# Graph attention with residual LayerNorm: the closing stage regrouped, with row sums on VectorE alone and the turn inside the next block's matmuls

### What is the reference?

```python
def gnn(x, adj, W, b_W, a_vec, b_a):          # D = 128, N = 8192
    h = x @ W.T + b_W
    a1, a2 = (a_vec[:D_OUT], a_vec[D_OUT:])
    e = (h @ a1)[:, None] + (h @ a2)[None, :] + b_a[0]
    e = jnp.where(e > 0, e, 0.2 * e)
    scores = jnp.where(adjacency_matrix > 0, e, jnp.float32(NEG_INF))
    attention = jax.nn.softmax(scores, axis=1)
    return attention @ h
x = _layernorm(x + gnn(x, adj, ...), axis=-1)
```

### Which lines change?

ScalarE no longer scales. VectorE makes the row sums of a block in three steps, each reading PSUM: the negative sums times their factor, plus the positive high parts, plus the positive low parts. The turn of block b-1 stands after the third of the six tiles of round b and W is applied to block b-1 at the end of round b. The moments lag one round, the inverse deviation, the shift and the norm two. The matmul of the flags and the operations that work out the flag stand behind the last block's. `halves_sum` is defined and not called.

```diff
@@ -117,7 +117,7 @@
         range_part = sb("range_part", [P, 3], F32)
         ranges = sb("ranges", [P, 8], F32)
         far_flag = sb("far_flag", [P, 1], I32)
-        scaled = sb("scaled", [P, SLOTS, PARTS], F32)
+        scaled = sb("scaled", [P, SLOTS, DA], F32)
         high = sb("high", [P, SLOTS, DA], F32)
         num = sb("num", [P, SLOTS, DA], F32)
         rden = sb("rden", [P, BLOCKS], F32)
@@ -415,14 +415,6 @@
 
             act.wait_ge(u_exp, 1)
 
-            def scale(b):
-                act.wait_ge(acc_done, b + 1)
-                if b == 0:
-                    act.wait_ge(x_sq_done, GROUPS)
-                if b >= SLOTS:
-                    act.wait_ge(num_done, b - SLOTS + 1)
-                nc.scalar.mul(scaled[:, b % SLOTS, :], acc_pos(b), u[:, 0, b:b + 1]).then_inc(scaled_done, 1)
-
             def turned_out(n, b):
                 act.wait_ge(num_t_ps, n + 1)
                 if n >= SLOTS:
@@ -444,15 +436,14 @@
 
 
             nc.scalar.activation(warm[:], eps[:], ACT.Sqrt)
-            for b in range(BLOCKS + 4):
+            for b in range(BLOCKS + 2):
                 if b < BLOCKS:
-                    scale(b)
-                for n in closing(b, 4):
+                    turned_out(b, b)
+                for n in closing(b, 2):
+                    if n < BLOCKS - 1:
+                        norm(n, n)
+                for n in closing(b, 1):
                     deviation(n)
-                for n in closing(b, 2):
-                    turned_out(n, n)
-                for n in closing(b, 5):
-                    norm(n, n)
 
             flag = end_flag(act)
             with act.If(flag > 0):
@@ -562,21 +553,17 @@
                 for t in range(TILES - LAST, TILES):
                     if b == 0:
                         tile_ready(t)
+                    elif t == TILES - LAST // 2:
+                        turn(b - 1, b - 1)
                     last = tile_sums(t, b)
                 last.then_inc(acc_done, 1)
-                for n in closing(b, 3):
+                for n in closing(b, 1):
                     apply_w(n, n)
-                for n in closing(b, 2):
-                    turn(n, n)
-            for b in range(BLOCKS, BLOCKS + 3):
-                for n in closing(b, 3):
-                    apply_w(n, n)
-                for n in closing(b, 2):
-                    turn(n, n)
-                if b == BLOCKS + 1:
-                    pe.wait_ge(any_none_done, 1)
-                    pe.wait_ge(range_step, 9)
-                    nc.tensor.matmul(psum[:, 0, PARTS:PARTS + 2], mean_of[:], flags[:, 0:2], start=True, stop=True).then_inc(flags_ps, 1)
+            turn(BLOCKS - 1, BLOCKS - 1)
+            apply_w(BLOCKS - 1, BLOCKS - 1)
+            pe.wait_ge(any_none_done, 1)
+            pe.wait_ge(range_step, 9)
+            nc.tensor.matmul(psum[:, 0, PARTS:PARTS + 2], mean_of[:], flags[:, 0:2], start=True, stop=True).then_inc(flags_ps, 1)
 
             flag = end_flag(pe)
             with pe.If(flag > 0):
@@ -832,18 +819,27 @@
                     range_over_first()
                 if p == PAIRS - 1:
                     rest_of_rows()
+            def halves_sum(b):
+                dve.wait_ge(acc_done, b + 1)
+                nc.vector.tensor_copy(low[:, b % SLOTS, :], acc_pos(b)[:, DA:PARTS]).then_inc(low_done, 1)
+
+            def negative_sum(b):
+                dve.wait_ge(acc_done, b + 1)
+                if b == 0:
+                    dve.wait_ge(x_sq_done, GROUPS)
+                nc.vector.tensor_scalar(scaled[:, b % SLOTS, :], acc_neg(b), u[:, 1, b:b + 1], TINY, ALU.mult, ALU.add).then_inc(scaled_done, 1)
+
+            def high_sum(b):
+                k = b % SLOTS
+                dve.wait_ge(scaled_done, b + 1)
+                nc.vector.scalar_tensor_tensor(high[:, k, :], acc_pos(b)[:, 0:DA], u[:, 0, b:b + 1], scaled[:, k, :], ALU.mult, ALU.add).then_inc(high_done, 1)
+
             def combine(b):
-                k = b % SLOTS
-                dve.wait_ge(u_exp, 1)
-                dve.wait_ge(scaled_done, b + 1)
-                nc.vector.scalar_tensor_tensor(high[:, k, :], acc_neg(b), u[:, 1, b:b + 1], scaled[:, k, 0:DA], ALU.mult, ALU.add).then_inc(high_done, 1)
-
-            def row_sums(b):
                 k = b % SLOTS
                 dve.wait_ge(high_done, b + 1)
                 if b >= SLOTS:
                     dve.wait_ge(num_t_ps, b - SLOTS + 1)
-                nc.vector.scalar_tensor_tensor(num[:, k, :], high[:, k, :], TINY, scaled[:, k, DA:PARTS], ALU.add, ALU.add).then_inc(num_done, 1)
+                nc.vector.scalar_tensor_tensor(num[:, k, :], acc_pos(b)[:, DA:PARTS], u[:, 0, b:b + 1], high[:, k, :], ALU.mult, ALU.add).then_inc(num_done, 1)
 
             def inverse(n):
 
@@ -885,26 +881,28 @@
                 nc.vector.scalar_tensor_tensor(mv[:, k, 3:4], mv[:, k, 0:1], -1.0, mv[:, k, 2:3], ALU.mult, ALU.mult).then_inc(shift_done, 1)
 
 
-            for b in range(BLOCKS + 4):
+            dve.wait_ge(u_exp, 1)
+            for b in range(BLOCKS + 2):
                 if b < BLOCKS:
-                    combine(b)
-                for n in closing(b, 3):
-                    add_up(n, n)
+                    negative_sum(b)
+                for n in closing(b, 2):
+                    inverse_deviation(n)
                 if b < BLOCKS:
-                    row_sums(b)
-                for n in closing(b, 3):
-                    moments(n)
-                for n in closing(b, 4):
-                    inverse_deviation(n)
-                for n in closing(b, 3):
-                    gather(n)
-                for n in closing(b, 4):
+                    high_sum(b)
+                for n in closing(b, 2):
                     if n < BLOCKS - 1:
                         shift(n)
                     else:
                         last_norm(n)
                 if b < BLOCKS:
+                    combine(b)
+                for n in closing(b, 1):
+                    add_up(n, n)
+                if b < BLOCKS:
                     inverse(b)
+                for n in closing(b, 1):
+                    moments(n)
+                    gather(n)
                 if b == 2:
                     largest_square()
                     range_flag()
@@ -913,11 +911,10 @@
                     nc.vector.tensor_scalar(none[:], rden[:], NO_SUM, None, ALU.is_gt).then_inc(none_done, 1)
                     dve.wait_ge(none_done, 1)
                     nc.vector.tensor_reduce(flags[:, 1:2], none[:], AX.X, ALU.max).then_inc(any_none_done, 1)
-                if b == BLOCKS + 1:
-                    dve.wait_ge(flags_ps, 1)
-                    nc.vector.tensor_scalar(flags[:, 2:4], psum[:, 0, PARTS:PARTS + 2], 0.0, None, ALU.is_gt).then_inc(flags_sb, 1)
-                    dve.wait_ge(flags_sb, 1)
-                    nc.vector.scalar_tensor_tensor(far_flag[:], flags[:, 2:3], 2.0, flags[:, 3:4], ALU.mult, ALU.max).then_inc(flag_done, 1)
+            dve.wait_ge(flags_ps, 1)
+            nc.vector.tensor_scalar(flags[:, 2:4], psum[:, 0, PARTS:PARTS + 2], 0.0, None, ALU.is_gt).then_inc(flags_sb, 1)
+            dve.wait_ge(flags_sb, 1)
+            nc.vector.scalar_tensor_tensor(far_flag[:], flags[:, 2:3], 2.0, flags[:, 3:4], ALU.mult, ALU.max).then_inc(flag_done, 1)
 
             flag = end_flag(dve)
             with dve.If(flag > 0):
```

### What does the profiler show before the change?

How to read it: one execution, slowest core, us unless ns; L and a number is a source line. 1 busy time by engine, 2 the same in 40 slices (tenths; PEclk the granted TensorE clock), 3 DMA queues, 4 the chain that set the end, 5 groups by cost and what they waited for, 6 DMA issues and landing times.

```text
span 156.5 us, 4198 instructions; the slowest of 8 cores (153.5 to 156.5 us)
## 1 busy us (share of the span) xinstructions
PE 136.9 (87%) x1615; PEld 122.4 (78%) x1615; DVE 139.4 (89%) x379; ACT 129.0 (82%) x176; POOL 1.1 (1%) x10
## 2 busy tenths in 40 slices
PE   6997786969897799999999997999999999799620
PEld 1685676968786699999999996998999999699520
DVE  4579999999999999999986979999999999877780
ACT  3168879799987999999996999897999999635660
POOL 2000000000000000000000000000000000000000
PEclk9999999999999689999999999999999999999985
DMA  4999999999999999999999999999999200000111
GB/s 79 190 260 378 318 325 323 330 349 318 342 336 339 350 333 338 341 355 326 301 336 335 343 324 343 335 350 347 331 341 322 86 4 0 4 2 0 50 52 48
DMA packets 7800, 39.87 MB, mean 255 GB/s; under 512 B 864, under 2 KB 2144, under 8 KB 3808
## 3 DMA queue, kind: packets, MB, share of 16 engines
q1 hardware_dynamic: 7776, 39.56, 76.5%
HBM read 39.03 MB, written 0.52 MB: 253 GB/s over the span
## 4 chain that ended last, share of the span: by engine, by line
DVE 26%; DMA 19%; ACT 10%; PE 8%; issue 6%; DVEq 0%; ACTq 0%
DMA adj_ring<-adj_t 19%; DVE edge L714 6%; ACT sign L351 6%; DVE parts L699 4%; DVE prod L665 4%; PE psum L519 3%; DVE masks L719 3%; PE psum L517 3%; DVE masks L724 3%; ACT scaled L383 2%; DVE scrap L638 2%; ACT edge L369 1%; DVE y L860 1%; ACT parts L364 1%; PE psum L556 1%
## 5 line engine op out<-in xcount | busy, mean ns | idle before, releaser
L517 PE MATMUL psum<-parts,masks 128*128 128x258 f16 x512 | 119.8, 275 | 10.0 <-DVE masks L724 6.8
L519 PE MATMUL psum<-parts,masks 128*128 128x129 f16 x1024 | 119.8, 223 | 0.0
L519 PEld LDWEIGHTS psum<-parts,masks 128*128 128x128 fp8e4 x1024 | 100.6, 98 | 7.2
L351 ACT ACTIVATE sign<-s_row,s_neg 128x1024 int8<-128x1024 f32 x63 | 68.5, 1137 | 0.0
L517 PEld LDWEIGHTS psum<-parts,masks 128*128 128x128 fp8e4 x512 | 50.7, 99 | 12.7 <-DVE masks L724 7.8
L714 DVE TENSOR_SCALAR edge<-adj_ring 128x1024 uint8<-128x1024 int32 (+1 forms) x31 | 27.8, 896 | 2.7 <-DMA adj_ring<-adj_t 2.7
L369 ACT ACTIVATE edge<-adj_ring,half 128x1024 int8<-128x1024 int32 x19 | 21.7, 1141 | 5.1 <-DMA adj_ring<-adj_t 5.1
L719 DVE SCALAR_TENSOR_TENSOR masks<-edge,sign 128x512 uint32<-128x512 uint32 (+1 forms) x33 | 22.2, 674 | 1.3 <-ACT edge L369 0.5
L724 DVE SCALAR_TENSOR_TENSOR masks<-edge,masks 128x512 uint32<-128x512 uint32 (+1 forms) x33 | 22.2, 673 | 0.3
L665 DVE TENSOR_TENSOR prod<-x_all,vk 128x1032 f32<-128x1032 f32 (+1 forms) x17 | 19.7, 1166 | 0.2
L699 DVE TENSOR_TENSOR parts<-prod,parts 128x1032 f16<-128x1032 f32 x15 | 18.4, 1228 | 0.0
(11 more groups left out here) (87 smaller groups left out, 64.8 us busy)
## 6 DMA issues: line engine op xcount, KB each, us to landing
adj_ring<-adj_t SPq DMA_DIRECT2D x31, 1024.0 KB, 26.8
x_all<-x_groups SPq DMA_DIRECT2D x7, 516.0 KB, 27.9
adj_ring<-adj_t SPq DMA_DIRECT2D x2, 512.0 KB, 9.4
x_all<-x_groups SPq DMA_DIRECT2D x2, 258.0 KB, 6.8
xt_own<-x_t SPq DMA_DIRECT2D x1, 512.0 KB, 5.7
x_rows<-x_own SPq DMA_DIRECT2D x1, 512.0 KB, 26.8
out<-o SPq DMA_DIRECT2D x8, 64.0 KB, 1.6
par<-params SPq DMA_DIRECT2D x1, 128.0 KB, 26.5
```

The lines of the kernel that those rows point to most:

```text
L351: nc.scalar.activation(sign[:, p % SIGN_RING, k * R:(k + 1) * R], s1_row[:], ACT.Sign, bias=s2_neg[:, t:t + 1], scale=-1.0).then_inc(sign_ ...
L517: nc.tensor.matmul(acc_pos(b), mask(0), part(0, 0, PARTS), start=(t == 0), stop=(t == TILES - 1), skip_group_check=True)
L519: last = nc.tensor.matmul(acc_neg(b), mask(1), part(1, lo, lo + DA), start=False, stop=(t == TILES - 1 and lo > 0), skip_group_check=True)
```

### How fast was the old version?

| | |
|---|---|
| time, median of 3 | 158.2 us (157.5 to 158.3) |
| the profiled execution's own time | 158.4 us |
| its span, slowest core | 156.5 us (cores 153.5 to 156.5) |
| busy: TensorE, VectorE, ScalarE | 136.9, 139.4, 129.0 us |
| closing stage, 134.2 to 146.2 us: TensorE, VectorE, ScalarE busy | 11.94, 9.32, 5.88 us of 12.00 |
| after it, 146.2 to 156.5 us: the same | 2.20, 5.36, 4.24 us of 10.30 |
| granted TensorE clock in the two | 1.00, 0.74 |

### What happened to the run time?

Slower: a run takes 3.0% more time than it did.

The changed kernel takes 162.8 us (median of 6, 161.5 to 163.3) against 158.1 us; the ratio is 1.030 (95% interval 1.026 to 1.033). The profiled execution is the fastest of the six, 161.5 us.

The account below looks back on a forecast made before the run. TensorE was taken to bound the closing stage, now waiting for VectorE's row sums each round. Sums +5.4 and tail -1.8 gave about +3.6 us, plus 0 to 0.4 for the flag: 161.9 us, range 160.2 to 163.4.

Parts of the forecast that it names:

- The turn becomes a stop of TensorE in every round: Closing stage, turn in mid-round: TensorE waits 0.4 to 0.5 us for row sums; a round becomes about 2.25 instead of 1.77.
- The row sums on VectorE alone do no harm by themselves: VectorE, closing stage: no separate cost given; three dependent operations reading PSUM give the sums about 1.2 us after accumulation.
- The spacing of 0.39 us between dependent operations: VectorE's row sums: one operation lasts 0.35 us and a dependent one starts 0.39 us after it.
- The first rounds and the range tests cost extra, 5 to 5.6 us in all by the end of the sums: Closing stage: rounds 1 and 2 lose about 1.3 and 0.9 us, range tests delay sums some 0.6; accumulation ends 5 to 5.6 later.
- The tail shrinks from 6.4 to 4.6 us: From the last block's accumulation to the last norm: 4.6 us against 6.4, including about 0.4 of round 6's work.
- The late flag adds 0 to 0.4 us, mostly behind the store: After the last norm: the flag adds 0 to 0.4 us, mostly hidden behind the store.

### Why was the prediction right?

The forecast was 161.9 us, and 162.8 was measured. It rested on the steps below; the last of them was mis-sized.

**The turn becomes a stop of TensorE in every round: right, and the main cause.** It was said that the turn of a block, placed after three tiles of the next block, comes before the block's row sums are made, so that a round grows from 1.77 to 2.25 us. Measured: 2.24. The three dependent operations take 1.16 us from the end of the block's sums to the end of the last of them (147.65 to 148.81), while TensorE has one W matmul and three tiles to do, less than 1 us. With this one part of the change put into the kernel before, and all else as it was, the time rose from 157.4 to 163.5 us (ratio 1.037, 1.032 to 1.041), and the stretch to the end of the last block's sums from 12.09 to 17.98 us. That is the cause of the loss. The wait was said to be 0.4 to 0.5 us in a round. The profile shows 0.26 of TensorE idle in a steady one; the other 0.2 us of the 0.47 lost do not show as idle time, as the last matmul's record runs on for 0.17 us after the next one could have started (it lasts 0.28 us, and matmuls follow each other after 0.11 or 0.12).

**The row sums on VectorE alone do no harm by themselves: implied, and right.** The forecast priced them only through the turn's wait. Put alone into the kernel before, they left the time where it was (ratio 0.999, 0.995 to 1.003), though VectorE was then busy 11.62 of 12.10 us. And with ScalarE's scaling put back into the changed kernel the time was 163.4 us (ratio 1.032, 1.024 to 1.039). The chain through ScalarE is not shorter.

**The spacing of 0.39 us between dependent operations: right.** The three operations started at 147.67, 148.06 and 148.44. An operation of the same length that depends on nothing new is followed after 0.26 to 0.27 us (148.71 to 148.97, for the addition of the older block). So in this kernel a dependency costs 0.12 us. The Trainium skill, "VectorE: DVE Perf Modes", section "The DRAIN you can't avoid", says that the next operation does not start until the pipe is empty, and that one that is not held starts earlier. The trace agrees with the earlier start: where nothing new is waited for, the next operation starts 0.08 us before the record of the one of 0.34 or 0.35 ends. The same section of the Trainium skill says of eight copies in a row that "the semaphore costs nothing extra here"; it does not agree with operations that each wait for the one before, 0.39 us against 0.26, and here the measurement decides.

**The first rounds and the range tests cost extra, 5 to 5.6 us in all by the end of the sums: right.** Measured: 5.16 us, on every core. The first two rounds with a stop were to lose 1.3 and 0.9 us and lost 1.2 and 0.9; the third lost 0.7 instead of 0.5, as before the change it had no W matmul. The range tests made their round 2.73 us long instead of 2.24, 0.5 us where 0.6 was expected.

**The tail shrinks from 6.4 to 4.6 us: right.** Measured: from 6.49 to 4.65, mean of the cores. With fewer rounds of lag, less is left to do behind the last block.

**The late flag adds 0 to 0.4 us, mostly behind the store: mis-sized.** The exit after the last norm grew from 4.01 to 5.12 us. In the changed kernel the flag ends 0.26 us after the last norm, where before it ended 1.8 to 2.1 us ahead of it. The span ends 4.6 to 5.2 us after the flag in the changed kernel, and 5.5 to 6.3 us after it before. Moving the flag's two operations ahead of the last inverse deviation, into a wait for ScalarE that was there anyway, brought the exit back from 5.12 to 4.39 us without moving the norm. The mistake was to weigh the flag against the store's 1.5 us; what comes behind a flag is longer. SyncE's waits at the end tell the two cases apart (line 76 is the end of the program, where it waits for TensorE's sequencer, line 297 the wait for the last stores; us in total, times, longest). Before:

```profile
SPq L76 <- PEq L76: 0.5, 1, 0.5
SPq L297 <- DMA out<-o: 0.3, 1, 0.3
```

In the changed kernel:

```profile
SPq L76 <- PEq L76: 3.4, 1, 3.4
```

On its eight cores SyncE waits 3.0 to 3.6 us for TensorE's sequencer and at most 0.2 for the stores. With the flag early it waits 0.8 to 2.5 us for the stores and 0.3 to 2.2 for TensorE's sequencer: so behind a late flag the store hides almost nothing.

The DMA queues of the changed kernel, from just after the flag to the end, show instruction packets:

```profile
q8 instruction: 1, 0.02, 1.3%
q14 instruction: 2, 0.02, 1.2%
```

The Trainium skill, "Runtime: NRT & Kernel Launch", section "Instruction fetch mechanics", says that a taken branch with a target outside the loaded window has to fetch it by DMA first. The packets after the flag agree, and in the kernel before there are six behind the flag and none in the 6.6 us ahead of it (in the changed kernel three behind it and one in the 6.7 us ahead); how much of the 5 us they make, no run here shows.

The whole came out 0.9 us low. The flag had been given about 0.1 us of the sum and the exit grew by 1.1, so 1.0 of the miss is there; the delay of the sums was 0.2 less than the 5.4 that went into the sum, and the tail as forecast. The stages of the profiled executions add up to 4.4 us and the medians differ by 4.7.

What stays open: when the turn of the changed kernel was moved to the end of the round, TensorE's sums ended 3.4 us earlier, but the time was 162.1 us (ratio 1.024, 1.016 to 1.032). The last rounds took 2.09 us, in a loop from VectorE's row sums over TensorE's turn, ScalarE's copy and root, and back to VectorE, which waited 0.25 us for the root; the last block's row sums were late and the tail was 7.55 us. With the flag early as well it was 160.8 us (ratio 1.015, 1.006 to 1.025). So in the change's short lags a second limit lies right under the first. Whether it goes away with another order on ScalarE, or with one operation less on VectorE, was not tried.

### What carries over to other kernels?

Where an engine that bounds a stage is given an operation that depends on its own last result through another engine, count the work that it has in between: here 1 us of matmuls against a chain of 1.2 us. The price was more than the difference, 0.47 us or more in each of seven rounds, as the overlap of one matmul with the next is lost at a stop too. The shorter lags took 1.8 us off the tail once, and the early turn that came with them lengthened every round, 5.2 us in all. Here a value that every engine branches on belonged ahead of the last result, in a wait that was there anyway: that gave 0.7 us.

### What did the runs show of the hardware that was not expected?

TensorE's clock fell on some cores after two short stops near each other. On one core of the kernel before with the turn in the middle, the matmuls had waited 1.07 us for the last masks, ran for 1.3 us, and waited 0.68 us for the first turn. After that the granted clock fell to the lower level, 1.2 GHz (share 0.50), for some 3.4 us. The windows of that core (the figure after POOL is the granted clock):

```profile
132.20:134.00 1.80, 1.32 (x15) 1.07 (x15) 1.58 (x4) 0.94 (x3) 0.00 (x0) 1.00 0.00 0
134.00:136.00 2.00, 1.69 (x11) 1.41 (x12) 0.41 (x2) 0.00 (x0) 0.00 (x0) 0.60 0.03 8
136.00:138.00 2.00, 1.91 (x15) 1.39 (x13) 0.81 (x3) 0.48 (x1) 0.00 (x0) 0.54 0.01 4
138.00:140.00 2.00, 1.32 (x19) 1.08 (x17) 0.70 (x3) 0.63 (x2) 0.00 (x0) 1.00 0.00 0
```

A matmul of 258 columns then took 0.42 us instead of 0.27, and its sums ended after 18.86 us where seven cores had 17.98: 0.9 us. The same was seen on one core of the changed kernel with the flag early (18.33 against 17.26) and on two with ScalarE's scaling back (18.5 against 17.6). All four had the same two waits, 1.07 us for the masks and 0.68 to 0.85 for the first turn. Of the ten cores with these waits in the four kernels that have the turn in the middle, these four fell and six did not, among them the changed kernel's slowest, which kept 2.4 GHz. None of the other 22 cores of these kernels fell, whose wait for the masks was shorter, and none of the 15 cores with a wait of 1.07 us in the other four kernels, which have no long stop for a first turn. So two such stops went with every fall seen here; what decides between the cores that have both, no run shows.
